# Gathers on Pool with and without a memset of an unused tile behind each one

## The edit

Pool no longer writes the unused tile in propagate and mlp; the tile, its semaphore and the arguments that carried them go. The gathers, their order, their buffers and their waits stay.

```diff
-REST = 128
...
-def gather(pool, table, idx_all, gat, gathered, st, pos, rows, rest=None, rested=None):
+def gather(pool, table, idx_all, gat, gathered, st, pos, rows):
 
     i = st.s
     for u in range(TU):
...
         pool.indirect_dma_start(gat[i][:, u, :], None, table,
                                 bass.IndirectOffsetOnAxis(ap=idx_all[:, c:c + 1], axis=0),
                                 bounds_check=rows - 1, oob_is_err=False).then_inc(gathered[i], 16)
-        if rest is not None:
-            wait(pool, rested, st.n * TU + u)
-            pool.memset(rest[:, :], 0.0).then_inc(rested, 1)
...
         s = Scope(nc, ctx, "pr")
-        rest = s.sb("rest", [P, REST])
-        rested = s.sem("rested")
...
-                    gather(pool, e.SD, e.idxsd, gat, gathered, st, st.n, EP, rest, rested)
+                    gather(pool, e.SD, e.idxsd, gat, gathered, st, st.n, EP)
...
         s = Scope(nc, ctx, "ml")
-        rest = s.sb("rest", [P, REST])
-        rested = s.sem("rested")
...
-                    gather(pool, e.U2, e.idx2, gat, gathered, st, st.n, EP + NP, rest, rested)
+                    gather(pool, e.U2, e.idx2, gat, gathered, st, st.n, EP + NP)
```

## What the kernel has to compute

```python
# layer 1 (its second half is the stage "propagate")
gate = jnp.exp(jnp.clip(cosim.sum(-1, keepdims=True), -5.0, 5.0))
src_diff = jax.ops.segment_sum(h_src - h_dst, dst, num_segments=n_nodes)
h_diff = jax.ops.segment_sum(src_diff[src] * gate, dst, num_segments=n_nodes)
out = jax.nn.relu(h_diff @ W_ffn.T + b_ffn)

# layer 2 (the stage "mlp")
agg = jax.ops.segment_sum(x[src], dst, num_segments=x.shape[0])
h = (1.0 + EPS) * x + agg
h = jax.nn.relu(h @ W0 + b0)
return h @ W1 + b1

# around each layer
h = jnp.maximum(_layernorm(x, axis=-1), 0.0)
x = x + layer(h, ...)
```

## The kernel as it stood

| what | value |
|---|---|
| time, median of 3 runs | 6195.22 us (6193.31 to 6201.44) |
| time of the profiled execution | 6195.52 us |
| its span in the profile | 6193.7 us |
| Pool busy | 3864.5 us (62% of the span), 3983 instructions |
| TensorE busy | 5013.1 us (81%) |
| VectorE busy | 4517.1 us (73%) |
| ScalarE busy | 2488.5 us (40%) |
| span of Pool's memsets in propagate | starts from 3790.8 to 4359.1 us |
| span of Pool's memsets in mlp | starts from 4388.1 to 4945.6 us |

### One profiled run, no edit

How to read it: one execution, slowest core, us unless ns; L and a number is a source line. 1 busy time by engine, 2 the same in 40 slices (tenths; PEclk the granted TensorE clock), 3 DMA queues, 4 the chain that set the end, 5 groups by cost and what they waited for, 6 DMA issues and landing times. The chain is left out here.

```text
span 6193.7 us, 73617 instructions
## 1 busy us (share of the span) xinstructions
PE 5013.1 (81%) x19049; PEld 2686.4 (43%) x19049; DVE 4517.1 (73%) x7949; ACT 2488.5 (40%) x7048; POOL 3864.5 (62%) x3983
## 2 busy tenths in 40 slices
PE   0899489988999996999978886666688877878886
PEld 0455245544555553566644443222233334444443
DVE  4788377767888886999966665666688766666666
ACT  0788367763333332455533332222233333333333
POOL 1777787764444441000058887888788857777787
PEclk9999688889999998999965555555688866777666
DMA  9333145543333332999943333444566622222221
GB/s 357 109 105 105 34 134 136 136 119 80 81 80 79 81 80 46 277 286 285 285 108 83 83 83 79 115 114 114 121 164 165 156 75 66 65 65 64 63 59 41
DMA packets 868574, 739.52 MB, mean 119 GB/s; under 512 B 568092, under 2 KB 575218, under 8 KB 868032
## 3 DMA queue, kind: packets, MB, share of 16 engines
q1 hardware_dynamic: 566112, 525.53, 29.8%
q0 software_dynamic: 102464, 90.84, 8.1%
q10 hardware_dynamic: 199584, 118.45, 6.3%
HBM read 461.89 MB, written 276.55 MB: 119 GB/s over the span
## 5 line engine op out<-in xcount | busy, mean ns | idle before, releaser
L1298 POOL DMA_INDIRECT df_hs<-u,keep_idx x396 | 510.0, 1288 | 829.4 <-POOLq L209 709.1
L832 POOL DMA_INDIRECT sc_xg<-t,keep_gather x396 | 466.2, 1177 | 546.1 <-DVE sc_h L194 413.8
L748 POOL DMA_INDIRECT t<-keep_ptr_pay,keep_scat_ptr x396 | 472.1, 1192 | 253.4 <-issue 128.8
L1298 POOL DMA_INDIRECT hd_gat<-u,keep_idx x396 | 487.2, 1230 | 157.0 <-issue 115.2
L758 POOL DMA_INDIRECT den_xd<-t,keep_gather x396 | 474.3, 1198 | 122.3 <-issue 115.8
L1831 POOL DMA_INDIRECT out_x<-hd_x,keep_scat_out x396 | 451.0, 1139 | 146.7 <-issue 119.1
L1298 POOL DMA_INDIRECT pr_gat<-sd,keep_idxsd x396 | 411.8, 1040 | 88.8 <-issue 70.8
L1298 POOL DMA_INDIRECT ml_gat<-u,keep_idx x396 | 401.1, 1013 | 98.6 <-issue 70.3
L629 ACT ACTIVATE den_dh<-den_den_dn_cent,den_den_dn_rstd 128x64 f32<-128x64 f32 x1584 | 397.8, 335 | 4.8 <-DVE den_den_dn_rstd L609 0.5
L1287 PE MATMUL at_ps_m<-at_vx,keep_msg_twice 128*128 128x512 f32 x792 | 364.2, 603 | 24.4 <-DVE at_vx L1178 24.4
L981 PE MATMUL sc_ps_r<-sc_qx,keep_weights 128*64 128x512 f32 x792 | 361.1, 598 | 1.0 <-DVE sc_prod L896 1.0
(11 more groups left out here) (297 smaller groups left out, 13083.3 us busy)
## 6 DMA issues: line engine op xcount, KB each, us to landing
u<-den_dh SPq DMA_DIRECT2D x198, 256.0 KB
t<-tab_row ACTq DMA_DIRECT2D x99, 272.0 KB, 11.3
tab_x<-in_x SPq DMA_DIRECT2D x99, 256.0 KB
den_dx<-in_x SPq DMA_DIRECT2D x99, 256.0 KB
out_x<-den_dx SPq DMA_DIRECT2D x99, 256.0 KB
sc_et<-in_etype_row SPq DMA_DIRECT2D x99, 256.0 KB
at_v<-vt SPq DMA_DIRECT2D x198, 128.0 KB, 5.4
at_et<-in_etype_row SPq DMA_DIRECT2D x99, 256.0 KB
```

Of the source, the lines that this page charges most:

```text
L748: pool.indirect_dma_start(pairs, bass.IndirectOffsetOnAxis(ap=e.scat_ptr[:, c:c + 1], axis=0), e.ptr_pay[:, c, :], None, bounds_check=NP * ...
L832: pool.indirect_dma_start(xg[i][:, u, :], None, e.T0, bass.IndirectOffsetOnAxis(ap=e.gather0[:, b.n, u:u + 1], axis=0), bounds_check=NP - ...
L1298: pool.indirect_dma_start(gat[i][:, u, :], None, table, bass.IndirectOffsetOnAxis(ap=idx_all[:, c:c + 1], axis=0), bounds_check=rows - 1, ...
```

## Measured

The kernel now needs 1.2% less time.

The kernel after the change takes 6124.97 us (median of 4 runs, 6116.06 to 6130.86) against 6194.53 us before (a fourth run added, 6193.31 to 6201.44): a ratio of 0.9884, with a 95% interval of 0.9867 to 0.9901. It became faster by 1.2%; 6254 us had been predicted, slower.

The account below looks back on a forecast made before the run. Pool was taken to pace propagate and mlp: removing memsets saves 174.8 us, longer gaps return some 95, but stretched gathers at 1.50 us make 1188 us against 1129, plus 59 us, so 6254 us, range 6165 to 6290.

Parts of the forecast that it names:

- Pool paces both stages: Propagate and mlp: Pool's gathers, memsets and gaps take 569.9 and 559.3 us, 1.44 and 1.41 us a gather; other engines follow.
- The gap grows from 0.18 to 0.30 us once gather follows gather: Propagate and mlp: gap before a gather, 0.18 us behind a memset, becomes about 0.30 us, giving back some 95 us.
- that way of ending: Propagate and mlp, strongest opposing case: gathers stay 1.01 to 1.04 us, 792 x 0.12 us less, 6100 us; faster given 0.25.
- The gathers would stretch to one each 1.50 us once no memset lay between them: Propagate and mlp: 792 gathers at 1.50 us each, waits included, 1188 us against 1129, plus 59 us.
- a pause that spares Pool a hold-up at whatever takes the descriptors: Propagate and mlp: the memset avoids hold-ups of quick gathers; 1.04 and 1.01 us behind memsets, 1.20 to 1.29 back to back.

## Looking back

### Why the prediction was wrong

**Main cause of the outcome.** In propagate and mlp Pool's stream of gathers sets the pace, and each memset lay in that stream. Removing 792 memsets of 221 ns took 174.8 us from Pool; the gaps before the gathers, longer by 0.12 us each, gave back 99 us, and the gathers 4.7 us. That leaves 71 us by the trace and 69.6 us by the medians (6194.53 to 6124.97 us).

**Pool paces both stages: right.** With memsets of 256 columns in place of 128, the kernel before took 85.7 us longer, and its 792 longer memsets add up to 85 us. The longer memsets were not hidden behind another engine.

**The gap grows from 0.18 to 0.30 us once gather follows gather: right.** 95 us had been reckoned for it, and 99 were measured. The prediction then named 95 us also as what would be saved with gathers of unchanged length. That was a slip in the sum: 174.8 - 95 is 80 us, which put that way of ending at about 6115 us, not 6100.

**The gathers would stretch to one each 1.50 us once no memset lay between them: wrong, and this step turned the sign.** They stayed at 1054 and 1011 ns, one each 537.7 / 396 = 1.36 and 520.5 / 396 = 1.31 us with the gap. The prediction saw gathers of 1.20 to 1.29 us on average in three stages without memsets and of 1.01 to 1.04 us in the two stages with them, and took the memset for the cause, a pause that spares Pool a hold-up at whatever takes the descriptors. The stages also differ in what VectorE does meanwhile, and in the two that were experimented on that is the cause. A gather that starts while VectorE reads two SBUF inputs, and not close to that instruction's beginning or end, is held, and ends 0.8 to 0.9 us after VectorE's instruction. In difference about 3.2 us of each group were such instructions, two scans of 1.27 and 1.25 us and one of 0.67 us. With the scans' second input put into PSUM, the memory that TensorE writes its products to, the same scans were as long as before, the gathers fell from 1277 to 1020 ns and the kernel after the change from 6125 to 6030 us. Put the other way, one more 1.2 us scan from two SBUF inputs in propagate raised its gathers to 1198 ns and the time to 6190 us; the same scan with one input from PSUM left them at 1045 ns and the time at 6132.5 us. And memsets added behind the gathers of difference left those at 1227 ns: the pause protected next to nothing.

The Trainium skill has this rule on the page "SBUF — State Buffer", section "Who interferes with whom": VectorE's second SBUF input comes through a read interface that it shares with Pool, so it contends with a Pool instruction that reads SBUF and not with one that only writes it. The trace agrees on both sides, if a gather counts as reading SBUF because its row numbers lie there, which no run tested by itself. A gather took 1.64 us where it started under such a scan and 1.00 us under the same scan with one input from PSUM; and of the memsets added to difference, 153 ran wholly inside such an instruction and none took more than 232 ns.

**What the trace before had already said.** Gathers of difference and of propagate in the kernel before, with min/median/max in ns:

```profile
L1298 POOL DMA_INDIRECT df_hs<-u,keep_idx x396: 992/997/2007, 3141.4 to 3770.0; - x198
L1298 POOL DMA_INDIRECT pr_gat<-sd,keep_idxsd x396: 995/1002/1323, 3789.8 to 4358.1; - x198
```

The gathers of difference had a median of 997 ns with a mean of 1288 and a maximum of 2007: most were not held at all, although all of them followed each other without a memset. In propagate before the change some gathers reached 1323 ns in spite of the memset behind each. A mean hid both facts. In order of time beside VectorE, held and free gathers could have been told apart.

**What stays open.** The stretched gathers of heads (1201 ns after the change) and of dense were not experimented on. The trace after the change points to the same cause: of the gathers above 1.05 us, 196 of 198 in heads and 147 of 149 in dense began inside a VectorE instruction with two SBUF inputs, and the other four 0.01 to 0.03 us before one. That moving an operand would shorten them too is not shown.

### What to carry to other kernels

Before a difference between two stages is put down to one thing that they do not share, lay one slow instruction beside what every other engine does at that moment; a mean that is well above its median asks for it. Where Pool's gathers set the pace, count the time in which VectorE reads two SBUF tiles, and give its long instructions one operand from PSUM where a bank is free: in difference that was worth 95 us by the medians, more than the 70 us of the change itself. An instruction in the stream of the engine that sets the pace costs its length, less what the gap behind it is shorter than the one that it replaces.

### What the runs showed of the hardware

What decides whether VectorE holds a gather is the moment at which it starts. After the change, 197 gathers of difference started inside a VectorE instruction with two SBUF inputs; the 157 that were held all started more than 0.05 us after its beginning and more than 0.18 us before its end. A gather that started 0.12 us before such an instruction of 0.67 us ended ran on beside the next scan and took 1.01 us. No gather was seen to hold VectorE up in return: 11 of them started up to 0.09 us before a scan with two SBUF inputs and were not held, and each of those scans took 1.27 us. The gap before a gather is 0.30 us behind another gather, 0.20 us behind a one-column memset and 0.18 us behind one of 128 or 256 columns, whose lengths were 118, 221 and 328 ns.
